# Cross attention and experts of a decoder layer: the next stage's norm tile by tile, step registers loaded first

## The chip, the cores and the metric

One Trainium2 chip, and one of its cores. A core has five engines that run side by side, each with its own queue of instructions: TensorE (PE in the profile; its weight loads are PEld), VectorE (DVE), ScalarE (ACT), GpSimd (POOL) and SyncE (SP). The part of an engine that reads its queue and works on registers is its sequencer (PEq, PEldq, DVEq in the rows). The metric is the time of one execution on the device, in microseconds; lower is better.

## The reference

The program is a pre-norm decoder layer for 8 sequences of 512 tokens with 256 features, all in fp32. Three blocks are added to x one after another:

```python
x = x + attn(layernorm(x))                 # causal self-attention, 16 heads of 16
x = x + xattn(layernorm(x), ctx, ctx)      # one head of 256 over 512 context rows
x = x + ffn(layernorm(x))                  # a block of its own, with attention and experts
```

The second block is `softmax((h Wq + bq)(ctx Wk + bk)^T)(ctx Wv + bv)`, with h the layernorm of x. The third is

```python
h = layernorm(x, ln1_scale, ln1_shift)
x = x + attention(h, wq, wk, wv, wo, bo)   # causal, 16 heads
h = layernorm(x, ln2_scale, ln2_shift)
scores = h @ gate_w                        # two of 8 experts per token
weight = one_hot(topk(scores, 2)) * softmax(topk_scores)
out = sum_e weight[e] * ((silu(h @ w1[e]) * (h @ w2[e])) @ w3[e])
x = x + out
```

The input of the third block is itself a layernorm of x, so its `ln1` is a norm of a norm. For its first sequence the kernel makes that norm ahead, while the cross attention is still running.

## The kernel before

The work runs in four stages, each a block with one queue per engine and a barrier at its end: self-attention, cross attention (`cross_phase`), the attention of the third block, and the experts (`expert_phase`). x stays in `x_sb`, 32 tiles of 128 tokens. `P` is 128, `TT` = 4 tiles per sequence, `NSEQ` = 8.

**Cross attention.** `each_body` writes the body for every sequence c out in full, from c = -1 to 8, on every engine. A body has four slots, (c, 0) to (c, 3), one per query tile, and a slot has three steps (`slots`). Step 0 is the score product of tile qt, step 1 the transposes of the probabilities of the tile before, step 2 the product with the values of the tile before that. Beside them `CROSS_HOOKS` hangs the preparations for sequence c + 1 into the steps: the statistics and `ct0`, `ct1` (transposes of ctx) in slot 0, the norm and `k0`, `k1` in slot 1, `ht0`, `ht1` (transposes of the normed x) and `v0` in slot 2, `q0`, `q1` and `v1` in slot 3. Every product takes its operands as a high and a low part, so each result in PSUM is copied by ScalarE (`..._hi`) and subtracted by VectorE (`..._lo`) before PE may read it. In a slot VectorE does row_max and minus_max (L1497, L1499), which ScalarE's exponentials need, then the low halves of that slot's hooks and probabilities (L1484, L1548), then the reciprocal and the sum into x (L1512, L1516).

At the end of each slot ScalarE copies one half-row of expert weights (L1477) and GpSimd subtracts it from the original (L1598), so that the expert stage finds its weights in two parts. At two places VectorE also works ahead for the third block: `next_stats` at the end of (4,3) and `next_norm` at the end of (5,3). GpSimd's `next_powers` behind (4,3) makes the roots and `next_rows` behind (7,2) the second norm.

**Experts.** The tokens were sorted by expert into `MT` = 71 tiles of 128 rows; `tile_expert` holds the expert of each tile. `each_tile` writes six steps out, then a loop of 16 turns with four steps in it, then three more steps; a step j is at three tiles at once (`parts`): it turns the rows of tile j + 2, makes the hidden values of j + 1 and the output of j. On PE a step is `ht` (transposes of hidden, L1780), `turn` (transposes of rows, L1787), the products a and b (L1798) and the output (L1806). The weights are picked by the expert, whose number is read from memory into a register (`value_load`, L1771 on PE, L1849 on VectorE): once for the hidden products, once for the output. VectorE makes the low half of the turned rows (L1838), the hidden values (L1843, it raises hidden_done) and the weighted result (L1850), which GpSimd adds to the output with a scatter (L1758).

## Time and profile before

| | |
|---|---|
| median of 3 runs | 1598.29 us (1594.14 to 1599.64) |
| the profiled execution | 1598.64 us, of which its span is 1596.9 |
| busy, share of the span | PE 91%, DVE 58%, ACT 50%, POOL 42% |
| cross attention | about 470 to 686 us |
| experts | from about 1210 us to the end |

Busy shares are means over stages with different limits, so a stage is read by its own views. PE's busy time is modelled from overlapping products and is no measure of its pace; that is read from the starts of equal instructions. In a timeline row the first number is the start from the beginning of the span, the second the length, and the bracket at the end is the idle time of the engine ahead of it and what ended it. The chain of work follows the last instruction back to what released it.

### The profile page before, as it was taken

What the parts mean: (1) busy time and instruction counts of PE and PEld (TensorE: products, weight loads), DVE (VectorE), ACT (ScalarE), POOL (GpSimd) and SP (SyncE); (2) the same over time, 40 slices, a digit from 0 to 9 for tenths busy, and PEclk for the clock granted to TensorE, in tenths of its full rate; (3) what the DMA queues carried; (4) which work ended last, traced back from release to release, by engine and by line L of the source; (5) the groups of instructions that cost most, each with busy time, mean ns of one, the idle gap of its engine ahead of it and who ended that gap; (6) DMA issues with size and microseconds to landing.
All of it is one profiled execution on the core that took longest, in us unless ns stands there. A gap on an engine that the chain in (4) does not pass through costs nothing. (4 is left out here: it accounts for less than half of the span.)

```text
span 1596.9 us, 30523 instructions
## 1 busy us (share of the span) xinstructions
PE 1447.8 (91%) x9786; PEld 1009.0 (63%) x9787; DVE 924.3 (58%) x2170; ACT 795.5 (50%) x1625; POOL 666.9 (42%) x708
## 2 busy tenths in 40 slices
PE   3799999999968999979999999999845999999997
PEld 2455555566537888855555655565334888888886
DVE  3677677776716777648787787777441323333332
ACT  1266566655634555425666566566512444444442
POOL 4245454454212334354547666663431323323332
PEclk9799999999988999979999999999867999999999
DMA  7532333233122454433334433443492333233331
GB/s 130 154 102 91 101 101 94 84 101 100 49 61 89 134 183 152 139 125 112 101 98 131 133 117 121 128 134 103 171 377 68 52 49 50 48 49 52 50 51 22
DMA packets 175109, 168.09 MB, mean 105 GB/s; under 512 B 48528, under 2 KB 159504, under 8 KB 173968
## 3 DMA queue, kind: packets, MB, share of 16 engines
q1 hardware_dynamic: 151712, 131.65, 27.6%
q0 software_dynamic: 13296, 17.09, 6.2%
q10 hardware_dynamic: 9984, 17.85, 3.3%
q8 instruction: 67, 1.10, 0.3%
q14 instruction: 50, 0.41, 0.1%
HBM read 101.53 MB, written 65.87 MB: 105 GB/s over the span
## 5 line engine op out<-in xcount | busy, mean ns | idle before, releaser
L1005 DVE TENSOR_REDUCE self_maxes<-self_row 128x1 f32<-128x384 f32 (+3 forms) x352 | 214.2, 637 | 98.3 <-PE self_row L507 96.8
L1005 DVE TENSOR_REDUCE ffn_maxes<-ffn_row 128x1 f32<-128x384 f32 (+3 forms) x352 | 216.0, 636 | 85.6 <-PE ffn_row L507 84.7
L684 ACT ACTIVATE self_probs<-self_key 128x512 f32<-128x512 f32 (+1 forms) x352 | 185.6, 558 | 96.2 <-PE self_key L519 92.5
L684 ACT ACTIVATE ffn_probs<-ffn_key 128x512 f32<-128x512 f32 (+1 forms) x352 | 186.2, 558 | 93.4 <-PE ffn_key L519 89.9
L1758 POOL DMA_INDIRECT out_dram<-y_sb,expert_meta x71 | 114.8, 1617 | 275.7 <-DVE y_sb L1850 181.9
L1126 POOL TENSOR_SCALAR_AFFINE_SELECT self_probs<-self_probs 128x512 f32<-128x512 f32 x128 | 80.5, 635 | 161.6 <-ACT self_probs L684 161.5
L504 PE MATMUL self_row<-k_rows,self_q_rows 96*128 96x384 bf16 (+3 forms) x512 | 131.5, 309 | 16.4 <-DMA k_rows<-self_parts 12.6
L1817 ACT ACTIVATE y_sb<-expert_ht 128x512 f32<-128x512 f32 x71 | 42.4, 597 | 201.2 <-PE expert_ht L1780 201.2
L504 PE MATMUL ffn_row<-k_rows,ffn_q_rows 96*128 96x384 bf16 (+3 forms) x512 | 131.3, 309 | 12.1 <-DVE ffn_maxes L1005 9.2
L1806 PE MATMUL expert_out<-x_sb,y_sb 128*128 x568 | 134.2, 379 | 0.8 <-ACT y_sb L1817 0.8
L519 PE MATMUL ffn_key<-ffn_q_rows,k_rows 98*128 98x256 bf16 (+3 forms) x512 | 127.7, 302 | 5.3 <-DMA ffn_q_rows<-ffn_max 3.7
L519 PE MATMUL self_key<-self_q_rows,k_rows 98*128 98x256 bf16 (+3 forms) x512 | 127.5, 301 | 2.5 <-DMA self_q_rows<-self_max 1.2
L1126 POOL TENSOR_SCALAR_AFFINE_SELECT ffn_probs<-ffn_probs 128x512 f32<-128x512 f32 x128 | 82.3, 651 | 109.0 <-ACT ffn_probs L684 108.6
L1806 PEld LDWEIGHTS expert_out<-x_sb,y_sb 128*128 128x128 f32 x568 | 107.6, 190 | 17.8 <-issue 1.0
L1850 DVE TENSOR_SCALAR y_sb<-expert_out,expert_meta 128x256 f32<-128x256 f32 x71 | 34.4, 484 | 133.1 <-PE expert_out L1806 70.3
L531 PE MATMUL ffn_ctx<-ffn_probs,values 128*32 128x512 f32 (+3 forms) x1024 | 98.9, 460 | 1.7 <-ACT ffn_ctx_raw L734 1.7
L531 PE MATMUL self_ctx<-self_probs,values 128*32 128x512 f32 (+3 forms) x1024 | 95.0, 444 | 1.3 <-ACT self_ctx_raw L734 1.2
L1798 PE MATMUL expert_a<-hidden_w,expert_rows_t_hi 128*128 x284 | 95.6, 418 | 0.4 <-DVE expert_rows_t_lo L1838 0.3
L504 PEld LDWEIGHTS self_row<-k_rows,self_q_rows 96*128 96x128 bf16 x512 | 42.8, 99 | 74.4 <-DVE self_maxes L1005 34.2
L507 PE MATMUL self_row<-neg_mask,ident_bf 128*128 128x128 bf16 (+2 forms) x352 | 88.1, 250 | 0.0
L507 PE MATMUL ffn_row<-neg_mask,ident_bf 128*128 128x128 bf16 (+2 forms) x352 | 88.0, 250 | 0.0
L1798 PE MATMUL expert_b<-hidden_w,expert_rows_t_hi 128*128 x284 | 87.6, 389 | 0.0
(329 smaller groups left out, 3358.6 us busy)
## 6 DMA issues: line engine op xcount, KB each, us to landing
split_weights<-y_sb SPq DMA_DIRECT2D x64, 256.0 KB, 2.6
hidden_w<-split_weights ACTq DMA_DIRECT2D x8, 2048.0 KB
self_q_rows<-self_parts SPq DMA_DIRECT2D x192, 64.0 KB, 2.3
k_rows<-self_parts SPq DMA_DIRECT2D x192, 64.0 KB, 2.2
ffn_q_rows<-ffn_parts SPq DMA_DIRECT2D x192, 64.0 KB, 2.3
k_rows<-ffn_parts SPq DMA_DIRECT2D x192, 64.0 KB, 2.2
y_sb<-sorted_rows SPq DMA_DIRECT2D x71, 128.0 KB, 2.1
y_sb<-in_L_ffn_w_dram SPq DMA_DIRECT2D x32, 256.0 KB, 3.3
```

Of the source, the lines that this page charges most:

```text
L504: pe.matmul(out[:, k * n:(k + 1) * n], q_rows[g][0:SROWS, h, qt * P:(qt + 1) * P], k_rows[g][0:SROWS, h, 0:n], start=(k == 0), stop=False, ...
L507: pe.matmul(diag, ident_bf[:], neg_mask[:, 0:len(heads), :], start=False, stop=True, skip_group_check=True).then_inc(row_scores, 1)
L519: mm = pe.matmul(out[:, k * n:(k + 1) * n], k_rows[g][0:MROWS, h, kt * P:(kt + 1) * P], q_rows[g][0:MROWS, h, kt * P:SEQ], start=True, sto ...
L531: mm = pe.matmul(ctx_ps[VCOLS * h:VCOLS * (h + 1), kt * P:SEQ], values[parity][:, kt, g * HG + h, :], p[:, h, :], start=(kt == 0), stop=(k ...
L684: act.activation(probs[g % 2][:, at:at + len(heads) * n], key_ps[(u + g) % 2][:, 0:len(heads) * n], ACT.Exp, scale=DK ** -0.5).then_inc(ex ...
L1005: dve.tensor_reduce(maxes[g % 2][:, heads[0]:heads[-1] + 1, qt], row_ps[step % ROW_BANKS][:, 0:len(heads) * n].rearrange("p (h n) -> p h n ...
L1126: pool.affine_select(out=p, in_=p, compare_op=ALU.is_ge, fill=0.0, base=0, pattern=[[0, HG], [1, P]], channel_multiplier=-1).then_inc(mask ...
L1758: pool.indirect_dma_start(out=out_rows, out_offset=bass.IndirectOffsetOnAxis(ap=meta[m][:, 0:1].bitcast(U32), axis=0), in_=result[k], in_o ...
L1798: mm = pe.matmul(ps[h][:], rows_t[x][h][:, kc, :], hidden_w[:, e, y, n, kc, :], start=(kc == 0 and x == y), stop=(kc == KC - 1 and x == 1))
L1806: mm = pe.matmul(out_ps[k][:, 0:D], hidden_t[k][:, hc, :], w3[:, e, hc, :], start=(hc == 0), stop=(hc == HC - 1))
L1817: act.activation(hidden_t[k].rearrange("p c n -> p (c n)"), ht_ps[0][:], ACT.Copy).then_inc(ht_done, 1)
L1850: dve.tensor_scalar(result[k], out_ps[k][:, 0:D], meta[m][:, bass.ds(e + 1, 1)], None, ALU.mult).then_inc(result_done, 1)
```

## The change

In the cross attention the lump of statistics is cut up: one tile of `bn_stats` at the end of (2,2), (2,3), (3,2) and (3,3), the aggregation of all four at the end of (4,2), and one tile of the norm at the end of (5,2), (5,3), (6,2) and (6,3). The semaphores count one more per tile, and GpSimd's powers follow the aggregation to (4,2). In the expert stage both reads of the expert's number stand at the beginning of PE's step, and VectorE's stands ahead of its waits.

```diff
@@ -1223,6 +1223,10 @@
 CROSS_STEPS = 3
+NEXT_STATS, NEXT_MEAN, NEXT_NORM = ((2, 2), (2, 3), (3, 2), (3, 3)), (4, 2), ((5, 2), (5, 3), (6, 2), (6, 3))
@@ -1548,30 +1552,34 @@
                                         ins = dve.scalar_tensor_tensor(out=lo, in0=src[:], scalar=bias[:, k:k + 1], in1=hi, op0=ALU.add,
                                                                        op1=ALU.subtract)
                                     ins.then_inc(misc_free[bank], 1)
-                        if (c, qt) == (4, 3):
-                            next_stats()
-                        if (c, qt) == (5, 3):
-                            next_norm()
-
-                def next_stats():
-
-                    dve.wait_ge(out_free, TT)
-                    for t in range(TT):
-                        ins = dve.bn_stats(next_stat[:, t, :], x_sb[:, t, :])
-                    ins.then_inc(ahead_steps, 1)
-                    dve.wait_ge(ahead_steps, 1)
+                        if (c, qt) in NEXT_STATS:
+                            next_stats(NEXT_STATS.index((c, qt)))
+                        if (c, qt) == NEXT_MEAN:
+                            next_mean()
+                        if (c, qt) in NEXT_NORM:
+                            next_norm(NEXT_NORM.index((c, qt)))
+
+                def next_stats(t):
+
+                    if t == 0:
+                        dve.wait_ge(out_free, TT)
+                    dve.bn_stats(next_stat[:, t, :], x_sb[:, t, :]).then_inc(ahead_steps, 1)
+
+                def next_mean():
+
+                    dve.wait_ge(ahead_steps, TT)
                     for t in range(TT):
                         ins = dve.bn_aggr(next_mv[:, t, :], next_stat[:, t, :])
                     ins.then_inc(ahead_steps, 1)
-                    dve.wait_ge(ahead_steps, 2)
+                    dve.wait_ge(ahead_steps, TT + 1)
                     dve.tensor_scalar(next_var[:], next_mv[:, :, 1], EPS, None, ALU.add).then_inc(ahead_steps, 1)
 
-                def next_norm():
-
-                    dve.wait_ge(ahead_powers, 1)
-                    for t in range(TT):
-                        ins = dve.tensor_scalar(y_sb[:, t, 0:D], x_sb[:, t, :], next_mv[:, t, 0:1], next_root[:, t:t + 1], ALU.subtract, ALU.mult)
-                    ins.then_inc(ahead_steps, 1)
+                def next_norm(t):
+
+                    if t == 0:
+                        dve.wait_ge(ahead_powers, 1)
+                    dve.tensor_scalar(y_sb[:, t, 0:D], x_sb[:, t, :], next_mv[:, t, 0:1], next_root[:, t:t + 1],
+                                      ALU.subtract, ALU.mult).then_inc(ahead_steps, 1)
 
                 each_body(dve, body)
 
@@ -1596,14 +1604,14 @@
                             n = c * TT + qt
                             pool.wait_ge(whole_high, n + 1)
                             pool.tensor_tensor(halves[n % 2][1], whole[n % 2], halves[n % 2][0], ALU.subtract).then_inc(whole_low, 1)
-                            if (c, qt) == (4, 3):
+                            if (c, qt) == NEXT_MEAN:
                                 next_powers()
                             if (c, qt) == (NSEQ - 1, 2):
                                 next_rows()
 
                 def next_powers():
 
-                    pool.wait_ge(ahead_steps, 3)
+                    pool.wait_ge(ahead_steps, TT + 2)
                     pool.tensor_tensor(next_root[:], next_var[:], minus_half[:].to_broadcast([P, TT]), ALU.pow).then_inc(ahead_powers, 1)
                     pool.wait_ge(ahead_powers, 1)
                     pool.tensor_tensor(var2[:], next_mv[:, :, 1], next_root[:], ALU.mult).then_inc(ahead_powers, 1)
@@ -1617,7 +1625,7 @@
                 def next_rows():
 
                     pool.wait_ge(ahead_powers, 5)
-                    pool.wait_ge(ahead_steps, 4)
+                    pool.wait_ge(ahead_steps, 2 * TT + 2)
                     pool.wait_ge(scores_done, (NSEQ - 1) * TT)
                     pool.tensor_tensor(next_hn[:], y_sb[:, 0:TT, 0:D], rstd2[:].unsqueeze(2).to_broadcast([P, TT, D]), ALU.mult)
 
@@ -1772,6 +1780,7 @@
 
                 def step(j, k, m):
                     turn, hid, out = parts(j)
+                    e_hid, e_out = (expert(tile) if tile is not None else None for tile in (hid, out))
                     if out is not None:
 
                         pe.wait_ge(hidden_done, out + 1)
@@ -1788,22 +1797,18 @@
                         mm.then_inc(turned, 1)
                     if hid is not None:
                         h = 1 - k
-                        e = expert(hid)
-
-
                         pe.wait_ge(rows_low, hid + 1)
                         for n, (ps, full) in enumerate(((a_ps, a_done), (b_ps, b_done))):
                             for kc in range(KC):
                                 for x, y in SPLIT:
-                                    mm = pe.matmul(ps[h][:], rows_t[x][h][:, kc, :], hidden_w[:, e, y, n, kc, :], start=(kc == 0 and x == y),
+                                    mm = pe.matmul(ps[h][:], rows_t[x][h][:, kc, :], hidden_w[:, e_hid, y, n, kc, :], start=(kc == 0 and x == y),
                                                    stop=(kc == KC - 1 and x == 1))
                             mm.then_inc(full, 1)
                     if out is not None:
-                        e = expert(out)
                         pe.wait_ge(ht_done, out + 1)
 
                         for hc in range(HC):
-                            mm = pe.matmul(out_ps[k][:, 0:D], hidden_t[k][:, hc, :], w3[:, e, hc, :], start=(hc == 0), stop=(hc == HC - 1))
+                            mm = pe.matmul(out_ps[k][:, 0:D], hidden_t[k][:, hc, :], w3[:, e_out, hc, :], start=(hc == 0), stop=(hc == HC - 1))
                         mm.then_inc(out_full, 1)
 
                 each_tile(pe, -2, step)
@@ -1842,11 +1847,11 @@
                         dve.wait_ge(b_done, hid + 1)
                         dve.tensor_tensor(hidden[h], b_ps[h][:], silu[h], ALU.mult).then_inc(hidden_done, 1)
                     if out is not None:
+                        e = dve.value_load(tile_expert[0:1, bass.ds(out, 1)], min_val=0, max_val=E_N - 1)
                         dve.wait_ge(out_full, out + 1)
 
                         wait(dve, stored[k], (out - k) * 8)
                         dve.wait_ge(meta_in[m], (out - m) * 4 + 16)
-                        e = dve.value_load(tile_expert[0:1, bass.ds(out, 1)], min_val=0, max_val=E_N - 1)
                         dve.tensor_scalar(result[k], out_ps[k][:, 0:D], meta[m][:, bass.ds(e + 1, 1)], None, ALU.mult).then_inc(result_done, 1)
 
                 each_tile(dve, -2, step)
```

What moves on VectorE in the cross attention, at the border between slot (4,3) and (5,0). Names: `next_stat`, `next_mv` and `next_var` belong to the norm made ahead. Before:

```order
L1484 TENSOR_TENSOR cross_values_lo<-cross_misc,cross_values_hi 128x512 [waits cross_misc_high2]
L1560 BN_STATS cross_next_stat<-x_sb 128x6 [waits cross_out_free]
L1560 BN_STATS cross_next_stat<-x_sb 128x6 x3
L1564 BN_AGGR cross_next_mv<-cross_next_stat 128x2 [waits cross_ahead_steps]
L1564 BN_AGGR cross_next_mv<-cross_next_stat 128x2 x3
L1567 TENSOR_SCALAR cross_next_var<-cross_next_mv 128x4 [waits cross_ahead_steps]
L1497 TENSOR_REDUCE cross_row_max<-cross_score 128x1 [waits cross_scores_done]
```

The same engine now, at the end of slot (2,2), where one tile stands between values_lo and row_max:

```order
L1520 SCALAR_TENSOR_TENSOR x_sb<-cross_out,cross_inv_sums,x_sb 128x256 [waits cross_out_full,cross_inv_done]
L1488 TENSOR_TENSOR cross_values_lo<-cross_misc,cross_values_hi 128x512 [waits cross_misc_high2]
L1566 BN_STATS cross_next_stat<-x_sb 128x6 [waits cross_out_free]
L1501 TENSOR_REDUCE cross_row_max<-cross_score 128x1 [waits cross_scores_done]
L1503 TENSOR_SCALAR cross_minus_max<-cross_row_max 128x1 [waits cross_max_done]
```

Nine instructions in one place became four places with one and one with five; the norm's four became four places with one.

PE's queue in the expert stage, just behind the start of the loop's body (a `MATMUL` of 128x256 or 128x512 is one product with its weight load, `ISA` an operation on registers). Before:

```order
L1708 UNCONDITIONAL_BRANCH
L1708 ISA
L86 REGISTER_ALU [waits expert_hidden_done]
L1780 MATMUL expert_ht<-ident,y_sb 128x128 [waits expert_ht_done]
L1780 MATMUL expert_ht<-ident,y_sb 128x128 x3
L1784 ISA
L1787 MATMUL expert_turn<-ident,y_sb 128x128 [waits expert_rows_t_done,expert_rows_in0]
L1787 MATMUL expert_turn<-ident,y_sb 128x128
L1771 ISA
L1771 TENSOR_LOAD route_tile_expert
L1771 ISA x2
L1798 ISA [waits expert_rows_low]
```

Now:

```order
L1716 UNCONDITIONAL_BRANCH
L1716 ISA
L1779 TENSOR_LOAD route_tile_expert
L1779 ISA x3
L1779 TENSOR_LOAD route_tile_expert
L1779 ISA x2
L1789 MATMUL expert_ht<-ident,y_sb 128x128 [waits expert_ht_done,expert_hidden_done]
L1789 MATMUL expert_ht<-ident,y_sb 128x128 x3
L1793 ISA
L1796 MATMUL expert_turn<-ident,y_sb 128x128 [waits expert_rows_t_done,expert_rows_in0]
L1796 MATMUL expert_turn<-ident,y_sb 128x128
L1804 ISA [waits expert_rows_low]
```

Both loads passed the wait for hidden_done and the six transposes; the load that stood ahead of the output products is the second of the two.

## Rows read from the trace of the kernel before

**Rows 1.** Windows: length; busy us of PE, PEld, DVE, ACT, POOL; PEclk.

```profile
589.64:613.37 23.73, 23.62 (x154) 20.90 (x153) 17.82 (x43) 12.89 (x26) 8.48 (x6) 1.00 0.55 187
613.37:638.88 25.51, 23.63 (x155) 20.90 (x153) 19.58 (x52) 12.82 (x26) 11.07 (x11) 1.00 0.39 124
638.88:666.27 27.39, 25.17 (x154) 22.30 (x153) 20.00 (x47) 12.81 (x26) 8.49 (x6) 0.94 0.35 116
648.68:652.09 3.41, 3.41 (x16) 3.21 (x15) 2.85 (x8) 1.84 (x4) 2.07 (x1) 0.50 0.00 0
```

**Rows 2.** The timeline of DVE at the start of two periods.

```profile
591.22 0.69 DVE L1497 TENSOR_REDUCE cross_row_max<-cross_score 128x1 f32<-128x512 f32 x1
...
614.81 1.40 DVE L1560 BATCH_NORM_STATS2 cross_next_stat<-x_sb 128x6 f32<-128x256 f32 x4
...
616.74 0.68 DVE L1497 TENSOR_REDUCE cross_row_max<-cross_score 128x1 f32<-128x512 f32 x1
```

**Rows 3.** Expert stage: chain of work (start, us), PEld's waits, PEld's timeline.

```profile
1225.19 1.73 PE expert_out L1806 x8
...
1261.08 1.73 PE expert_out L1806 x8
...
1577.97 1.73 PE expert_out L1806 x8
...
PEld expert_a L1798 <- issue: 4.0, 17, 0.7
...
1222.15 0.31 PEld L1798 LDWEIGHTS expert_a<-hidden_w,expert_rows_t_hi 128*128 128x128 f32 x2 [0.29 <-issue]
```

**Rows 4.** PE's sequencer by line (ns min/median/max, starts); timelines, experts.

```profile
L1771 PEldq TENSOR_LOAD <-route_tile_expert x142: 296/304/622, 1215.2 to 1583.8; - x142
...
L1771 PEldq FUSED_REGOPS  x2: 42/96/151, 1285.1 to 1285.6; - x2
...
L1806 PEldq FUSED_REGOPS  x4: 46/46/46, 1285.9 to 1286.2; - x4
...
L1708 PEldq COMPARE_BRANCH  x1: 220/220/220, 1280.9 to 1280.9; - x1
...
1287.32 0.69 DVE L1843 TENSOR_TENSOR y_sb<-expert_b,y_sb 128x512 f32<-128x512 f32 x1 [1.00 <-PE expert_b L1798]
...
1288.56 0.57 PEld L1780 LDWEIGHTS expert_ht<-ident,y_sb 128*128 128x128 f32 x4
```

**Rows 5.** Statistics and norm by line; POOL's timeline behind (4,3), (5,3).

```profile
L1560 DVE BATCH_NORM_STATS2 cross_next_stat<-x_sb x4: 408/410/417, 614.8 to 615.8; 128x6 f32<-128x256 f32 x4
...
L1573 DVE TENSOR_SCALAR y_sb<-x_sb,cross_next_mv,cross_next_root x4: 403/404/1374, 640.3 to 642.3; 128x256 f32<-128x256 f32 x4
...
614.76 1.28 POOL L1598 TENSOR_TENSOR y_sb<-y_sb 128x512 fp32r<-128x512 f32 x1 [6.16 <-ACT y_sb L1477]
...
640.27 1.27 POOL L1598 TENSOR_TENSOR y_sb<-y_sb 128x512 fp32r<-128x512 f32 x1 [6.16 <-ACT y_sb L1477]
```

**Rows 6.** The timeline of POOL and DVE behind a slot 2.

```profile
607.31 1.30 POOL L1598 TENSOR_TENSOR y_sb<-y_sb 128x512 fp32r<-128x512 f32 x1 [3.74 <-ACT y_sb L1477]
...
609.80 0.75 DVE L1548 SCALAR_TENSOR_TENSOR cross_q_t_lo<-cross_misc,cross_bq,cross_q_t_hi 128x512 fp32r<-128x512 f32 x1 [1.42 <-ACT cross_q_t_hi L1472]
...
611.41 0.75 DVE L1548 SCALAR_TENSOR_TENSOR cross_q_t_lo<-cross_misc,cross_bq,cross_q_t_hi 128x512 fp32r<-128x512 f32 x1 [0.26 <-ACT cross_q_t_hi L1472]
```

**Rows 7.** The timeline of DVE in the last sequence.

```profile
667.86 0.69 DVE L1497 TENSOR_REDUCE cross_row_max<-cross_score 128x1 f32<-128x512 f32 x1
...
670.07 0.69 DVE L1484 TENSOR_TENSOR cross_probs_t_lo<-cross_turn,cross_probs_t_hi 128x512 fp32r<-128x512 f32 x1 [1.33 <-ACT cross_probs_t_hi L1458]
...
671.27 0.68 DVE L1497 TENSOR_REDUCE cross_row_max<-cross_score 128x1 f32<-128x512 f32 x1
```

**Rows 8.** The chain of work at the end of the kernel.

```profile
1584.67 0.31 DVEq L1849
...
1585.29 0.06 DVEq L1850
```

## The prediction

> **What bounds the kernel now.** Three views are read, in this order. The first is the windows view, laid over three periods of the cross stage, each from the first score product of one sequence to that of the next. In an ordinary period TensorE (PE) is busy for 23.62 of 23.73 us. The period after slot (4,3) takes 25.51 and the one after slot (5,3) takes 27.39, with the same products in them [rows 1]. The statistics for the next stage stand at the first of these places and the norm at the second. The timeline of VectorE (DVE) shows why: row_max of the new sequence normally starts at 591.22, 1.58 us into its period, but behind (4,3) the lump stands ahead of it and it starts at 616.74, 3.37 into its period [rows 2]. Behind row_max come the statistics and the low half of ctx for the following sequence, for which PE waits, so at the end of a slot 3 nothing covers DVE. The longer period at the norm has two parts, an idle PE and then 3.41 us at a granted clock of 0.50 (the 1.2 GHz level), before which PE had stood idle [rows 1].
>
> The last view is the chain of work with PE's waits, in the expert stage. From 1225.19 to 1261.08 the chain makes seven tiles before the first return of the loop, 5.127 us each. From 1225.19 to 1577.97 it makes 68, which would be 348.64 us at that pace and are 352.78 [rows 3]. So 4.14 us lie over the pace of the array, and the waits of the weight loads for "issue", 17 times and 4.0 us together, say that PE's own sequencer is late there.
>
> **The statistics, one tile per slot.** Removed: the whole excess of that period, 25.51 - 23.73 = 1.78 us [rows 1]. Added: one tile at the ends of (2,2), (2,3), (3,2) and (3,3). Four take 1.40 us [rows 2] and one alone 0.41 [rows 5], so the next instruction starts (1.40 - 0.41) / 3 = 0.33 us after a tile. Behind a slot 3 row_max would start at 614.81 + 0.33, which is 1.77 us into the period against 1.58: 0.19 us late, and two such slots cost 0.38. Behind a slot 2 a tile costs nothing: row_max only delays ScalarE's exponentials, and DVE afterwards sits idle for 1.42 us before the low half of q [rows 6], more than the delay. The aggregation moves to (4,2), some 0.6 us of DVE in that same gap; its price is 0 to 0.6, and I take 0, since the gap is nearest. Pool's five powers move from behind (4,3) to behind (4,2), where Pool stands idle as well. Sum: -1.78 + 0.38 = -1.4 us.
>
> **The norm, one tile per slot.** Removed: 27.39 - 23.73 = 3.66 us, the low clock included [rows 1]. Three of the four tiles took 0.404 us and one 1.374. GpSimd's (POOL) subtraction for the split weights ran from 640.27 for 1.27 us and the first norm began at 640.3, just behind it, and ended just behind its end [rows 5]. The statistics behind (4,3) began at 614.81, the same distance behind such a subtraction (614.76), and none of the four took over 0.417: so the long tile comes from the norm's form. POOL's subtraction follows ScalarE's copy in each slot; at a slot 2 it starts at 607.31 [rows 6], again just as values_lo is done. So I take it that each of the four norms meets it and takes 1.37 us, where the lump met it once. An instruction seems to start some 0.08 us before the recorded end of the one ahead (616.74 against the end of the lump), so one norm holds DVE for 1.30.
> The Trainium skill (SBUF — State Buffer, section "Who interferes with whom") says that tensor_scalar can use the port pair that DVE shares with GpSimd, that whoever issues first has it for the whole instruction, and that the other blocks fully. The trace agrees at this one place, 1.374 us against 0.404. By the issue order that it names, a norm that came a little earlier would go free; that is the first rival below.
> The norm at (5,3) then makes row_max start at 640.3 + 1.3 - 638.9 = 2.7 into the period against 1.58, so 1.16 us late, all of it PE's. That stop is shorter than the one of the statistics, 1.78, and the period of the statistics kept a clock of 1.00 [rows 1], so I expect no low clock. The norm at (6,3): the last sequence has no statistics and no ctx behind row_max, but row_max, exponentials, copy, low half and the next row_max form a loop of 3.41 us, 667.86 to 671.27, in which DVE waits 1.33 for ScalarE [rows 7]; nothing in the loop waits for PE, so a late start stays to the end: 1.16 us again. The bounds of each of these two are 0.2 (no meeting) and 1.16. The norms at (5,2) and (6,2) delay row_max by the same 1.2 us. The second low half of q would end at 611.41 + 0.75 = 612.16, and the scores that read it begin at 613.37 [rows 1, 6]: 1.21 us of room, and 0.43 of idle time on the way. 0, at worst 0.4 each. Sum: -3.66 + 1.16 + 1.16 = -1.3 us.
>
> **Registers at the start of a step, on PE.** No load is removed, they move. A load takes 0.304 us in the median and up to 0.622; with its arithmetic and its check PE's sequencer needs from 1285.1 to 1285.9, about 0.75 us [rows 4]. Before, the first load of a step stands behind the ht and turn transposes, which the sequencer reaches only after hidden_done. That came at 1287.32 + 0.69 = 1288.01, and the array began ht at 1288.56, 0.55 us later; ht and turn fill another 0.76. So one load is just covered, and behind a return of the loop, where a branch and one more register operation stand in the row too and the loads are the long ones, it is not. Now both loads stand ahead of the wait for hidden_done. The sequencer had the last of the out products at 1286.2 [rows 4], so it has 1.8 us until hidden_done and 2.3 until the array wants ht. Two loads need 1.5, at the longest 2.1: covered. Behind a return the branch is over at about 1281.1 and the array wants ht near 1283.2: 1.5 of 2.1 us, covered too. What is late next on PE is then the array itself. Worth: -4.1 us for the 68 tiles, and -0.3 at the first one, where the weight loads waited 0.29 at 1222.15 [rows 3]. If the cover failed behind the returns alone, the 4.1 would stay.
>
> **The register on DVE.** The load leaves the time between out_full and the result: from 1584.67 to 1585.29, 0.62 us per tile [rows 8]. PE does not wait for a result, so in the stage that is slack. At the end it counts once, as the second last scatter starts 0.62 sooner and the last waits until that one has landed. -0.6 us.
>
> **The sum.** -1.4 - 1.3 - 4.1 - 0.3 - 0.6 = -7.7 us. The profiled execution took 1598.64 us (its span is 1596.9), which gives 1590.9; the median of the runs lies 0.35 lower, and so does my number: 1590.5.
>
> **The rivals.**
> 1. The norms go ahead of POOL's subtraction, and POOL waits. At the two slots 3 this saves 0.95 more each: 1588.6. For it, the distance is a few hundredths of a microsecond; against it, both are started by the same work of ScalarE in every slot. Chance 0.08.
> 2. A stop of 1.16 us brings the clock of 0.50 again. The dip cost what the 3.66 held beyond DVE's delay of about 2.1: 1.5 us. One gives 1592.0, two 1593.5. For it, the dip behind the norm; against it, none behind 1.78 us. Chance 0.15.
> 3. The expert stage does not change: what makes the sequencer late is the return of the loop and not the place of the load. 1590.5 + 4.1 = 1594.6. Against it, the branch is over well before hidden_done. Chance 0.13.
> The Trainium skill (Runtime: NRT & Kernel Launch, section "Instruction fetch mechanics") has a rule that speaks for this rival: a taken branch to a page not held forces a fetch before execution goes on. Here the branch itself took 0.22 us [rows 4], and no row shows what the sequencer would have done behind it without the wait.
> 4. Slower: two loads in a row are not covered. The place is ht in every tile, the price what the pair takes beyond 2.3 us, times 68. With 2.6 us (each load held up by the products queued ahead of it) it is 0.3 x 68 = 20 us, and with the gains of the cross stage 1608. It decides from 1.15 us per load with its arithmetic. Against it, none of 142 loads took over 0.622. Chance 0.05.
>
> **How the numbers follow.** The forecast has 0.55, and 0.04 is left for mixtures. A measurement of this kernel can tell about 0.3% from no change, 4.8 us, so "faster" ends at 1593.5. Faster: the forecast, rival 1, most of rival 2 and a little of 3, 0.80; same 0.15, from rival 3 and the rest of 2; slower 0.05. The range takes in rivals 1 and 2 and the edge of 3, with 1.5 to 2 us for the spread of the runs (1594.14 to 1599.64): 1586.5 to 1595.0.
>
> **What would show it.** Right: periods of 23.9 us behind (2,3) and (3,3), 23.7 behind (4,3), 24.9 behind (5,3) at a clock of 1.00; four norms of 1.37 us; tiles of 5.127 us throughout the expert stage, with no wait for issue at the returns. Wrong: norms of 0.40 us (rival 1), a clock of 0.50 near 650 us (rival 2), every fourth tile at 5.37 (rival 3), all tiles above 5.13 (rival 4).

## The result and the profile after

| | median | lowest to highest | runs |
|---|---|---|---|
| before | 1598.29 us | 1594.14 to 1599.64 | 5 |
| changed | 1589.96 us | 1586.68 to 1592.63 | 5 |

The ratio is 0.995, with a 95% interval of 0.9929 to 0.9972: a small gain, about 8 us, but clear of the noise. The prediction said 1590.5. The profiled execution of the changed kernel took 1586.68 us, span 1584.9, and is the fastest of its five. That is 12 us under the one of before, more than the medians differ by, so the first reading is by stage. These are windows from PE's first product of one stage to that of the next (length; busy us of PE, PEld, DVE, ACT, POOL; PEclk; DMA share; GB/s), before:

```profile
12.10:476.00 463.90, 421.74 (x3204) 246.16 (x3204) 297.12 (x612) 252.41 (x500) 187.27 (x221) 0.97 0.33 96
476.00:686.70 210.70, 197.57 (x1229) 173.70 (x1229) 148.98 (x360) 105.14 (x212) 72.40 (x55) 0.96 0.43 142
686.70:1213.60 526.90, 457.32 (x3509) 275.75 (x3510) 359.09 (x966) 278.00 (x558) 286.05 (x345) 0.93 0.43 142
1213.60:1596.80 383.20, 371.22 (x1846) 313.43 (x1846) 113.75 (x213) 159.77 (x356) 114.82 (x71) 0.99 0.30 47
```

and after:

```profile
12.10:469.70 457.60, 417.67 (x3205) 243.63 (x3205) 297.31 (x612) 252.03 (x500) 187.28 (x221) 0.98 0.33 97
469.70:677.30 207.60, 195.77 (x1229) 172.16 (x1230) 151.85 (x360) 105.09 (x212) 72.34 (x55) 0.97 0.44 144
677.30:1206.70 529.40, 458.52 (x3509) 276.03 (x3510) 359.08 (x966) 278.06 (x558) 286.22 (x345) 0.92 0.44 141
1206.70:1584.90 378.20, 366.82 (x1846) 312.25 (x1846) 113.74 (x213) 158.10 (x356) 110.64 (x71) 0.99 0.31 48
```

The change touches the second and the fourth stage: 3.1 and 5.0 us shorter, 8.1 together. The first and the third are the same code; they moved by -6.3 and +2.5 us, which is what one execution differs from another by. A change of 8 us can't be read from one pair of spans here, but it can be read from the stages that it touches.

**Cross attention.** The same view over four periods, from the first score product of one sequence to the next. They are those behind (2,3), (3,3), (4,3) and (5,3), to be compared with [rows 1]:

```profile
559.35:583.23 23.88, 23.60 (x154) 20.90 (x153) 18.29 (x45) 12.93 (x26) 8.46 (x6) 1.00 0.54 158
583.23:607.11 23.88, 23.60 (x154) 20.89 (x153) 18.96 (x49) 12.94 (x26) 11.11 (x11) 1.00 0.56 184
607.11:630.84 23.73, 23.62 (x154) 20.91 (x153) 19.06 (x45) 12.72 (x26) 8.46 (x6) 1.00 0.41 135
630.84:655.72 24.88, 23.63 (x154) 20.91 (x153) 20.16 (x46) 12.70 (x26) 8.47 (x6) 1.00 0.38 128
```

One tile of statistics behind a slot 3 costs 0.15 us (predicted 0.19), the period behind (4,3) is an ordinary one again, and the one with a norm costs 1.15 (predicted 1.16) at a clock of 1.00. Next come the timeline of DVE at that norm, POOL's subtraction beside it, and the norms and statistics by line (ns min/median/max, first and last start), to be compared with [rows 5]:

```profile
631.67 0.69 DVE L1488 TENSOR_TENSOR cross_values_lo<-cross_misc,cross_values_hi 128x512 fp32r<-128x512 f32 x1 [0.64 <-ACT cross_values_hi L1472]
632.28 1.38 DVE L1581 TENSOR_SCALAR y_sb<-x_sb,cross_next_mv,cross_next_root 128x256 f32<-128x256 f32 x1
633.58 0.68 DVE L1501 TENSOR_REDUCE cross_row_max<-cross_score 128x1 f32<-128x512 f32 x1
...
632.23 1.27 POOL L1606 TENSOR_TENSOR y_sb<-y_sb 128x512 fp32r<-128x512 f32 x1 [6.16 <-ACT y_sb L1481]
...
L1581 DVE TENSOR_SCALAR y_sb<-x_sb,cross_next_mv,cross_next_root x4: 1380/1388/1406, 624.8 to 657.2; 128x256 f32<-128x256 f32 x4
...
L1566 DVE BATCH_NORM_STATS2 cross_next_stat<-x_sb x4: 416/418/419, 553.3 to 584.7; 128x6 f32<-128x256 f32 x4
```

All four norms take 1.4 us, each begun within 0.1 us behind a subtraction. row_max starts at 633.58, 2.74 us into its period (predicted 2.7). From the last (c,0) to the end of the stage it is 677.3 - 655.7 = 21.6 us, against 686.7 - 666.3 = 20.4 before: the norm at (6,3) comes back there in full, as predicted. The lump of statistics, its four single tiles, the lump of norms and the norms at (5,3) and (6,3) give -1.78 + 0.30 - 3.66 + 1.15 + 1.14 = -2.85. The remaining 0.2 lies in the first sequence, 40.40 us against 40.14, which the change doesn't touch and which takes 39.7 to 40.6 in the other traces.

**Experts.** The chain of work, PEld's waits, and the loads of the register, to be compared with [rows 3, 4]:

```profile
1218.00 1.73 PE expert_out L1811 x8
...
1566.62 1.73 PE expert_out L1811 x8
...
PEld expert_out L1811 <- issue: 1.0, 1, 1.0
PEld expert_a L1804 <- issue: 0.7, 1, 0.7
...
L1779 PEldq TENSOR_LOAD <-route_tile_expert x142: 294/300/490, 1206.7 to 1569.9; - x142
L1850 DVEq TENSOR_LOAD <-route_tile_expert x71: 299/344/683, 1218.1 to 1573.4; - x71
```

68 tiles take 348.62 us where they took 352.78, which is 5.127 each, and the 17 waits of expert_a for issue are down to the first. From the last of these starts to the end of the span the kernel needs 18.3 us in place of 18.9. One thing was not foreseen: PE's loads are now almost all 0.30 us, with none of the many of 0.4 to 0.6 of before, while VectorE's got longer, up to 0.68.

### The profile page after: what moved, and what is told of

The parts are those of the page before. It is cut to its first block and busy times, and to the rows that moved or that the text cites. A ratio compares the mean times of both kernels' runs of the same rounds, so it can differ in the third digit from the quotient of the medians.

```text
span 1584.9 us, 30507 instructions
## 1 busy us (share of the span) xinstructions
PE 1438.8 (91%) x9786; PEld 1004.1 (63%) x9787; DVE 927.4 (59%) x2170; ACT 793.5 (50%) x1625; POOL 662.9 (42%) x708
## 5 line engine op out<-in xcount | busy, mean ns | idle before, releaser
L1766 POOL DMA_INDIRECT out_dram<-y_sb,expert_meta x71 | 110.6, 1558 | 275.3 <-DVE y_sb L1855 198.0
L1843 DVE TENSOR_TENSOR expert_rows_t_lo<-y_sb,expert_rows_t_hi 128x256 fp32r<-128x256 f32 x71 | 30.2, 426 | 134.2 <-ACT expert_rows_t_hi L1830 134.2
```

Source lines behind the costliest of these rows:

```text
L1766: pool.indirect_dma_start(out=out_rows, out_offset=bass.IndirectOffsetOnAxis(ap=meta[m][:, 0:1].bitcast(U32), axis=0), in_=result[k], in_o ...
```

## The experiments

The kernel before was run again beside each group: 1596.34 us (28 runs) beside the first four kernels (the two stages alone, PE's loads alone, the gap), 1591.76 (one run) beside the four with PE's loads moved one at a time or multiplied, and 1595.0 (11 runs) beside the last four (VectorE's load alone, the short subtraction, and the changed kernel and the gap once more). Where there is one run, only the trace is read.

### The cross stage alone

The changed kernel with all three loads of the expert stage back in their places.

```diff
-                    e_hid, e_out = (expert(tile) if tile is not None else None for tile in (hid, out))
...
+                        e = expert(hid)
                         pe.wait_ge(rows_low, hid + 1)
...
+                        e = expert(out)
                         pe.wait_ge(ht_done, out + 1)
```

> Only the cross attention's part of the change; the expert stage is as before. My theory (stalls of PE behind slot 3, each norm held by GpSimd's subtraction): about -2.8 us against before, so a ratio near 0.998; periods of 23.9 us behind (2,3) and (3,3), 23.7 behind (4,3), 24.9 behind (5,3), no granted clock of 0.50 between 600 and 660 us, expert tiles at 5.37 to 5.39 at every fourth. The rival that most of the gain is the cross part and the expert part moves nothing that counts (GpSimd's scatters set the end) says -8 us here.

1591.8 us (11 runs), ratio 0.9973 (0.9959 to 0.9988). The cross stage takes 207.6 us, the periods are 23.9, 23.9, 23.73 and 24.86; the 68 tiles take 352.88. PEld's waits are those of before:

```profile
PEld expert_a L1806 <- issue: 4.0, 17, 0.7
```

### The expert stage alone

The kernel before with the expert part of the diff.

> Only the expert stage's part of the change; the cross attention is as before. My theory (PE's sequencer is late behind each return of the loop, and the last result 0.62 us late): about -5.0 us, a ratio near 0.997; all 68 steady tiles at 5.127 us; cross periods of 25.5 and about 27.4 stay. The rival (the registers cost nothing that counts) says no change.

1592.39 us (12 runs), ratio 0.9971 (0.9957 to 0.9985); the 68 tiles take 348.61. The two halves give -4.5 and -4.0 us by the medians, each known to within about 2.3 us, which fits the 8 of the whole. By their traces the touched stages are 3.0 and 4.4 us shorter. The cross stage, which is the code of before, held a surprise. The windows of the periods behind (4,3) and (5,3), and of a part of each:

```profile
596.59:623.61 27.02, 25.14 (x153) 22.25 (x152) 19.80 (x53) 12.83 (x26) 12.60 (x13) 0.94 0.42 137
623.61:651.00 27.39, 25.17 (x154) 22.22 (x152) 19.99 (x47) 12.83 (x26) 8.54 (x7) 0.94 0.34 115
618.60:622.00 3.40, 3.40 (x15) 3.11 (x14) 3.11 (x9) 1.84 (x4) 1.59 (x1) 0.50 0.02 5
645.90:649.30 3.40, 3.40 (x14) 3.04 (x14) 3.18 (x9) 1.84 (x4) 1.52 (x1) 0.50 0.00 0
```

Here the stop of the statistics, PE idle for 1.84 us, is followed by a granted clock of 0.50 (the 1.2 GHz level) as well, and its period is 27.02 us in place of 25.51. In three other executions of the same cross code (the kernel before and two experiments below) it was not. So what the lump of statistics costs is 1.8 us in some executions and 3.3 in others.

### PE's two loads alone

As the last, with VectorE's load left behind its waits.

> Of the change only the loads on PE; VectorE's load stays behind its waits, the cross attention is as before. My theory: -4.4 us, so 0.6 us less gain than the whole expert part, because VectorE's load counts once, at the end; tiles at 5.127 us. The rival (VectorE's load is on the path of every tile, and PE's is not) says no gain here and tiles of 5.37 still there.

1592.11 us (12 runs), ratio 0.9975 (0.9959 to 0.999). 348.61 us for the 68 tiles, and 18.9 us from there to the end, the value of before; with VectorE's load moved it is 18.3 in every kernel whose tiles keep the pace of 5.127. So the 0.6 at the end is VectorE's. This run seemed to settle that only PE's loads can bring the 4.1. It doesn't, as VectorE's load alone shows further down.

### The work for the next stage in the gap of slot 3

Statistics, aggregation and norms two tiles at a time in step 2 of slot 3, between the sum for x and the low half of v, where DVE waits for ScalarE.

```diff
-NEXT_STATS, NEXT_MEAN, NEXT_NORM = ((2, 2), (2, 3), (3, 2), (3, 3)), (4, 2), ((5, 2), (5, 3), (6, 2), (6, 3))
+NEXT_STATS, NEXT_MEAN, NEXT_NORM = {(2, 3): (0, 1), (3, 3): (2, 3)}, (4, 3), {(5, 3): (0, 1), (6, 3): (2, 3)}
...
+                            if step == 2:
+                                for t in NEXT_STATS.get((c, qt), ()):
+                                    next_stats(t)
+                                if (c, qt) == NEXT_MEAN:
+                                    next_mean()
+                                for t in NEXT_NORM.get((c, qt), ()):
+                                    next_norm(t)
...
-                        if (c, qt) in NEXT_STATS:
-                            next_stats(NEXT_STATS.index((c, qt)))
-                        if (c, qt) == NEXT_MEAN:
-                            next_mean()
-                        if (c, qt) in NEXT_NORM:
-                            next_norm(NEXT_NORM.index((c, qt)))
```

> The whole change, but the work ahead stands inside slot 3, between the sum into x and the low half of v1, where VectorE sits idle for 1.45 us and GpSimd too: two statistics tiles each in (2,3) and (3,3), the aggregation in (4,3), two norm tiles each in (5,3) and (6,3). My theory: all of it is covered, no norm meets the subtraction (0.40 us each), every period is 23.7 us, and the cross attention is 2.7 us shorter than in the changed kernel: about 1587.3 where that one has 1590.0. The rival (a norm takes 1.38 us there as well, since what holds it is its own access to y_sb and not GpSimd's instruction) says two norms of 2.8 us in a gap of 1.45 and periods of 25 us behind (5,3).

1582.95 us (1578.24 to 1593.23, 6 runs), ratio 0.9922 (0.9894 to 0.9949). The four periods are 23.7 us each, the cross stage 204.9, and a norm takes 403 to 410 ns. It was run again beside the changed kernel, in the same rounds:

> The changed kernel once more, on the same chip and in the same rounds as the one with the norms in the gap: ratio 0.995 to the kernel before. Theory: cross stage 207.6 us, the four norms 1.38 to 1.41 us, 68 tiles 348.61 us.

> The kernel with the statistics, the aggregation and the norms in the middle of slot 3, between the sum for x and the copy of the low half of v. Theory: 2.7 us less than the changed kernel in these rounds (cross stage 204.9 against 207.6), ratio 0.993 to the kernel before. Rival: the median of its six runs, 1582.95, was a lucky draw from the spread of the untouched stages, and its median here does not differ from the changed kernel's.

The changed kernel: 1587.58 us (1583.72 to 1589.63, 6 runs), ratio 0.9945 (0.9924 to 0.9967). The gap version: 1585.55 (1582.67 to 1590.7, 6 runs), ratio 0.9942 (0.9919 to 0.9965). The medians differ by 2.0 us, but the ranges overlap and the ratios are the same within their intervals, so by the times alone 2.7 us is neither shown nor excluded. The traces show it, 2.9 us in the cross stage. The cross stage of the changed kernel, that of the gap version, and DVE's timeline in the gap:

```profile
471.30:679.20 207.90, 196.04 (x1228) 172.26 (x1229) 151.68 (x360) 104.84 (x212) 72.31 (x54) 0.97 0.43 144
```

```profile
471.60:676.60 205.00, 195.76 (x1229) 172.10 (x1230) 148.15 (x360) 105.38 (x212) 72.29 (x55) 0.97 0.44 146
...
631.37 0.48 DVE L1520 SCALAR_TENSOR_TENSOR x_sb<-cross_out,cross_inv_sums,x_sb 128x256 f32<-128x256 f32 x1
631.77 0.73 DVE L1582 TENSOR_SCALAR y_sb<-x_sb,cross_next_mv,cross_next_root 128x256 f32<-128x256 f32 x2
633.30 0.69 DVE L1488 TENSOR_TENSOR cross_values_lo<-cross_misc,cross_values_hi 128x512 fp32r<-128x512 f32 x1 [0.80 <-ACT cross_values_hi L1472]
```

Two norms fit in and DVE still waits 0.80 us for ScalarE behind them.

### One of PE's loads at a time

In the changed kernel, one load moved back to its old place, ahead of the output products (first) or ahead of the hidden products (second).

```diff
-                    e_hid, e_out = (expert(tile) if tile is not None else None for tile in (hid, out))
+                    e_hid = expert(hid) if hid is not None else None
...
+                        e_out = expert(out)
```

> The changed kernel, but only the load for the hidden products stands at the start of PE's step; the one for the output products stands ahead of them again, as before. My theory (only the load behind the six transposes was uncovered; the other lies under the b products): nothing is lost, the 68 tiles take 348.6 us, 5.127 each. The rival (it is the second wait of the sequencer in a step that tips it over, wherever it stands) says that part of the 4.1 us is back.

```diff
-                    e_hid, e_out = (expert(tile) if tile is not None else None for tile in (hid, out))
+                    e_out = expert(out) if out is not None else None
...
+                        e_hid = expert(hid)
```

> The changed kernel, but only the load for the output products stands at the start of the step; the one for the hidden products stands behind the transposes again. My theory: the whole loss is back, 68 tiles in about 352.8 us, with 5.35 to 5.40 at every fourth tile and loads of 0.4 to 0.6 us behind the transposes. The rival (the return of the loop costs what it costs because of the other load) says 348.6.

Both took 348.61 us for the 68 tiles (1585.89 and 1583.8 us in one run each). The second missed its expectation: the load behind the transposes stands where it stood before, its start 0.3 to 0.6 us ahead of the array's ht, but takes 0.30 us and not 0.60, and the tiles behind a return are on time. So neither its place in the row nor the return of the loop makes a tile late by itself; the load must also be long, and what made it long had changed with something else. Both kernels kept VectorE's load at the beginning.

Nor is the length enough by itself. In the kernel before 47 of PE's loads are long, but only 15 tiles take 5.35 to 5.40 us, and they are those behind the 15 returns. One of them in the chain of work, and PE's first load in it (ns min/median/max, start):

```profile
1281.83 1.73 PE expert_out L1806 x8
...
1287.21 1.73 PE expert_out L1806 x8
...
L1771 PEldq TENSOR_LOAD <-route_tile_expert x1: 599/599/599, 1283.1 to 1283.1; - x1
```

In the late tiles the load starts 1.29 to 1.33 us behind the start of the output products and takes 0.57 to 0.62, so it ends at 1.89 or later. In ten tiles it ends at 1.69 to 1.74, and they lose 0.04 us each; in 20 tiles a long load ends by 1.62, and they lose nothing. So a late tile needs both: the late start that it has behind a return, and a long load.

### Four and six loads on PE

The changed kernel with two, or four, further loads at the beginning of each step, their values unused.

```diff
+                    for tile in (hid, out):
+                        if tile is not None:
+                            expert(tile)
```

> The changed kernel with two more loads at the start of each PE step, whose values nobody uses, to measure the cover. In the changed kernel's trace a load takes 0.65 us of the sequencer, it is through with both 1.7 us before the array wants the transposes, and 1.2 us before it behind a return of the loop, where a pair takes 1.5. My theory: 1.3 of 1.7 us stays covered in a step, and behind a return 0.3 us shows: 68 tiles in about 348.6 + 16 x 0.3 = 353.4 us. The rival of the prediction (loads in a row are held up by the products queued ahead of them) says a load of more than 0.31 us and time lost in every tile.

> The changed kernel with four more unused loads at the start of each PE step, beyond the cover. My theory: 2.6 us against 1.7 of cover in a step is 0.9 us lost, and about 3.0 against 1.2 behind a return is 1.8: 68 tiles in about 348.6 + 52 x 0.9 + 16 x 1.8 = 424 us, and the whole kernel about 75 us slower. If the loads did not hold the sequencer, nothing would change.

Four loads: 1590.77 us, 349.19 for the 68 tiles, where 353.4 was expected. Six: 1657.35 us and 419.46, near the 424 expected. The waits for issue, with four and with six:

```profile
PEld expert_ht L1792 <- issue: 3.0, 15, 0.2
```

```profile
PEld expert_ht L1792 <- issue: 82.0, 69, 1.6
PE expert_ht L1792 <- issue: 56.3, 69, 1.2
```

A load mostly starts 0.64 to 0.65 us behind the one ahead of it. Four take 2.6 and are only just too long, where the prediction gave 2.3 of cover; six take 3.9 and cost (419.46 - 348.61) / 68 = 1.04 per tile. From both I estimate a cover of 2.6 to 2.9 us. The place of rival 4 is right, ht in every tile, and at two loads it is more than 1 us away.

### VectorE's load alone

The kernel before, with only this:

```diff
                     if out is not None:
+                        e = dve.value_load(tile_expert[0:1, bass.ds(out, 1)], min_val=0, max_val=E_N - 1)
                         dve.wait_ge(out_full, out + 1)
 
                         wait(dve, stored[k], (out - k) * 8)
                         dve.wait_ge(meta_in[m], (out - m) * 4 + 16)
-                        e = dve.value_load(tile_expert[0:1, bass.ds(out, 1)], min_val=0, max_val=E_N - 1)
```

> The kernel before, with only VectorE's load of the register moved to the beginning of its part of a step; TensorE's two loads stand where they stood. The first load of TensorE's step took 0.40 to 0.62 us in the kernel before, in three tiles of four, and 0.30 at the same place and time before the ht products once the other load was moved. Theory of the prediction (the lateness is made on TensorE's own sequencer): loads of 0.4 to 0.6 us and 352.8 us for the 68 tiles, as before. Rival (VectorE's load, which ran at 1304.44 to 1304.75 beside one of TensorE's, 1303.88 to 1304.48, holds it up): every load 0.30 us and 348.6 us for the 68 tiles.

1592.9 us in one run. PE's instructions are those of before, and yet the 68 tiles take 348.69 us and of the 17 waits for issue two are left:

```profile
PEld expert_a L1798 <- issue: 1.0, 2, 0.7
...
L1771 PEldq TENSOR_LOAD <-route_tile_expert x142: 295/300/518, 1214.1 to 1578.6; - x142
L1845 DVEq TENSOR_LOAD <-route_tile_expert x71: 299/351/687, 1224.3 to 1579.7; - x71
```

The long loads are now VectorE's. The rival's number came out, but not by the rival's mechanism: in the trace of before, 32 of PE's 47 long loads don't overlap a load of VectorE. What they share is the scatter. VectorE's result is what GpSimd's scatter waits for, so the moved load also moves the scatter's packets. Two loads of PE in the kernel before, each with the DMA share in 40 slices of one microsecond; first a long one, slices from 1303.5:

```profile
L1771 PEldq TENSOR_LOAD <-route_tile_expert x1: 598/598/598, 1303.9 to 1303.9; - x1
...
DMA  0000000000000000005979959925729959959295
```

then a short one, slices from 1308.5:

```profile
L1771 PEldq TENSOR_LOAD <-route_tile_expert x1: 300/300/300, 1309.1 to 1309.1; - x1
...
DMA  1000000000999996609223990990090022295799
```

A slice is 0.025 us. The packets (queue q0, the scatter's) start at about 1303.96, inside the long load, which runs from 1303.88 to 1304.48; in the other tile they start at 1308.75, 0.36 ahead of the load. Counted in the trace of before over all 204 loads of PE and VectorE from 1235 us on: in 48 the scatter's packets start between 0.1 us ahead of the load's start and 0.3 behind it, and 47 of these took over 0.35 us; of the other 156, none did. The tie is close: 30 of these loads begin between 0.10 us ahead of the packets' start and 0.09 behind it, and all 30 end 0.51 to 0.54 us behind it. In the kernel with PE's loads alone moved, one load is placed so, and it is the only long one. With VectorE's load moved it is VectorE's loads that are hit, for example this, with slices from 1306.3 of the kernel with VectorE's load alone:

```profile
L1845 DVEq TENSOR_LOAD <-route_tile_expert x1: 634/634/634, 1306.4 to 1306.4; - x1
...
DMA  0000000239638961598279969969397099799899
```

The bound of 0.3 us is too wide for VectorE's. In the changed kernel 48 loads are placed so and 32 are long; behind the start of the other 16 the packets come 0.26 to 0.29 us, and these take 0.30 to 0.34. With a bound of 0.2 the count has no exception in either kernel: 47 of 47 loads are long and 0 of 157 others before, 32 of 32 and 0 of 166 after. Nor does a count tell the packets from what GpSimd does ahead of them: in the kernel before they start 0.57 us behind the end of its scatter instruction every time.

### A short subtraction beside the norm

The changed kernel, with GpSimd's subtraction in the four slots with a norm cut to 16 columns. It leaves out the low half of the other columns of those four blocks of expert weights.

```diff
-                            pool.tensor_tensor(halves[n % 2][1], whole[n % 2], halves[n % 2][0], ALU.subtract).then_inc(whole_low, 1)
+                            cols = 16 if (c, qt) in NEXT_NORM else HID
+                            pool.tensor_tensor(halves[n % 2][1][:, 0:cols], whole[n % 2][:, 0:cols], halves[n % 2][0][:, 0:cols],
+                                               ALU.subtract).then_inc(whole_low, 1)
```

> The changed kernel, but GpSimd's subtraction in the four slots with a norm, (5,2), (5,3), (6,2), (6,3), handles only the first 16 columns; the rest of the low half of those four slots' blocks of the split expert weights is left out. The norms stay where they are. Theory (a norm meets GpSimd's subtraction and waits for its end, which is nearly all of its 1.4 us): the four norms take about 0.40 us; the period behind (5,3) is about 23.9 us in place of 24.88, and the cross stage about 205.7 us in place of 207.6, since the second half of that comes back at the last sequence. Rival (the norm's form is slow beside ScalarE's copy or another reader): the norms stay at 1.38 us, and the period and the stage as they are.

1586.52 us in one run; the cross stage takes 205.6 us, the norms 403 to 407 ns. POOL's and DVE's timeline at the norm of (5,3), and the window of the period:

```profile
636.32 0.22 POOL L1607 TENSOR_TENSOR y_sb<-y_sb 128x16 fp32r<-128x16 f32 x1 [7.18 <-ACT y_sb L1481]
...
636.37 0.41 DVE L1581 TENSOR_SCALAR y_sb<-x_sb,cross_next_mv,cross_next_root 128x256 f32<-128x256 f32 x1
...
621.92:645.83 23.91, 23.63 (x154) 20.90 (x153) 18.32 (x46) 12.89 (x26) 6.38 (x7) 1.00 0.39 132
```

The norm starts at the same distance behind the same instruction as in the changed kernel and takes 0.41 us, so the 1 us comes from the length of GpSimd's instruction and from nothing else in the slot.

## Why the prediction was right, and where it was not

**The size.** Predicted -7.7 us, measured -8.3 by the medians and -7.4 in the second comparison; in the traces the two touched stages give -8.1. The middle of the forecast also had luck in it: untouched stages move by 6 us from one execution to the next.

**The statistics.** Right in size for the ordinary case, 1.78 off and 0.15 on per slot 3 (0.19 predicted). What was missed is that the stop removed here brings the low clock in some executions, 1.5 us more.

**The norm.** Right: four norms of 1.4 us, 1.15 and 1.14 paid at (5,3) and (6,3), nothing at the slots 2. The experiment shows that the subtraction holds the norm: 1.38 us beside a long subtraction, 0.41 beside a short one, 0.40 with none near, while the statistics stay at 0.42 beside any. The port rule that the prediction drew from the Trainium skill (SBUF — State Buffer, "Who interferes with whom") fits this in the main. By its full block the norm would need its own 0.40 us behind the subtraction, but in the timeline above it ends at 633.66, 0.16 behind the subtraction's end at 633.50, so a part of it passes beside the subtraction. In no run did a norm go ahead of a whole subtraction, so the rule's word on the issue order stays untested. Rival 1 did not come: in the changed kernel the subtraction went first each time, by 0.03 to 0.05 us.

**The clock.** No low clock at the norm in any of the seven traces with the change's cross stage, where the stops are 1.2 us and less, as forecast. But the reason given in rival 2, that there was none behind 1.78 us, rested on one execution and doesn't hold: 1.84 us was followed by one in another.

**The registers of PE.** The sum, -4.1 us, is right to 0.05 (352.78 - 348.61 = 4.17), and the failing step is its cause. "So one load is just covered, and behind a return of the loop ... it is not" describes the late tile correctly: with a load of 0.60 us that starts 1.3 us into the tile, the array waits. But the 0.60 was taken as the property of that place ("the loads are the long ones"). The runs show that it depends on where the scatter's packets start, since with PE's row unchanged and VectorE's load alone moved the length is 0.30 and the tile is on time. That the forecast of this term came out is therefore partly luck: moving PE's loads takes them out of the scatter's way as well as out of the array's. Either move is enough, and their gains don't add.

**The register of DVE.** The step "in the stage that is slack" was wrong for the kernel before, for the same reason: the result is what the scatter waits for, and the scatter's start goes with how long PE's load takes. At the end the -0.6 is right (18.9 to 18.3).

**The first tile.** The -0.3 can't be told: from the first product a to the first output it took 8.83 us before, and between 8.50 and 9.83 in the kernels with PE's loads moved.

**Rival 3** is refuted in its number. Its mechanism has a share: the late tiles of before are those behind a return, where the load starts later, but with loads of 0.30 us the return costs nothing, wherever the load stands. The Trainium skill's rule on a taken branch (Runtime: NRT & Kernel Launch, "Instruction fetch mechanics") asks whether anything is fetched there. In the changed kernel the sequencer behind one return, with no wait between:

```profile
L1716 PEldq COMPARE_BRANCH  x1: 215/215/215, 1293.2 to 1293.2; - x1
...
L1779 PEldq TENSOR_LOAD <-route_tile_expert x2: 299/302/306, 1293.6 to 1294.3; - x2
```

The branch takes 0.22 us and the first load starts 0.4 behind its start, and so at all 15 returns (0.40 to 0.42), so no fetch held it up in this loop.

**Rival 4** did not come, as its place was right and its cover too small (2.3 us forecast, 2.6 to 2.9 by the experiments). Its time was also added up wrongly: with 0.3 x 68 = 20 us lost, the forecast's 1590.5 becomes about 1611 and not 1608.

## What to carry to other kernels

Work of one engine that is put into a stage of another is priced by what runs beside it: a VectorE norm of 0.40 us took 1.4 each time it started just behind a GpSimd subtraction of 1.3, and the same two norms in a gap of the same slot were free. Ahead of cutting a lump into pieces, ask what every piece will meet.

A duration that varies between places in a loop is a question, not a property of the place. Compare the long ones with the short ones against everything else that starts at that time, DMA packets included; here that would have shown that a load on VectorE and one on TensorE are tied by a scatter. And test parts alone in both directions: PE's loads alone gave the whole gain, which looked like proof until VectorE's alone gave it too.

Where untouched stages differ by as much as the gain, read the gain from the touched ones, and the total only from medians of many runs.

## What the hardware showed that was not expected

- A sequencer's load of one number from memory takes 0.30 us, and 0.35 to 0.7 when a scatter's packets start between 0.1 us ahead of the load's start and 0.2 behind it (47 of 47 against 0 of 157 in the trace of before, 32 of 32 against 0 of 166 in that of after). Packets already under way don't lengthen it (0.300 us at 1309.11, with packets from 1308.75). This was counted, not tried: no run moved the scatter alone, the packets and GpSimd's work ahead of them are not told apart, and why only the start matters stays open.
- The same stop of PE, 1.8 us, was followed by a granted clock of 0.50 for 3.4 us in one execution and not in three others; the stop of the norm lump, 2.2 us, was in all four.
- Four loads per step on PE, 2.6 us of sequencer time, cost 0.6 us in 68 tiles; six, 3.9 us of it, cost 71. What lies beyond the cover is paid in every tile.
